# Turning attention probabilities with VectorE blocks and on-chip transfers instead of TensorE transposes, with the key projection reading its context columns in a permuted order

## The chip, the cores and the metric

The kernel runs on one core of a Trainium2 chip. The metric is the device time of one execution in microseconds (us), the median of a few runs. TensorE multiplies matrices, ScalarE (ACT) and VectorE (DVE) work on tiles element by element, GpSimd (POOL) does the same without access to PSUM, and SyncE (SP) issues the transfers. Each engine takes its own instructions in program order and waits on semaphores.

## The reference

Three residual blocks on x of 8 x 128 x 512: cross-attention to a context of 8 x 2048 x 512 with 16 heads of 64, a self-attention with Sinkhorn normalization, and a routed feed-forward layer of 8 experts. The change lies in the first block alone:

```python
q = jnp.einsum('btd,dhk->bthk', query, Wq) + bq
k = jnp.einsum('bsd,dhk->bshk', key, Wk) + bk
v = jnp.einsum('bsd,dhk->bshk', value, Wv) + bv
q = q * (1.0 / np.sqrt(DK)).astype(np.float32)
scores = jnp.einsum('bshk,bthk->bhts', k, q)
probs = jax.nn.softmax(scores, axis=-1)
attn = jnp.einsum('bhts,bshk->bthk', probs, v)
out = jnp.einsum('bthk,hkd->btd', attn, Wo) + bo
```

Here `key` and `value` are both the context, T is 128 and S is 2048.

## The kernel before

Float32 products are made from two rounded parts of each operand, a high and a low part (`_hi`, `_lo`), with three matmuls of the parts in place of one. The context of a batch lies turned in SBUF (`ctxT_hi`, `ctxT_lo`: 512 features on 4 x 128 partitions, 2048 columns). Each batch has 16 heads in four groups of four, and each head four steps (j = 0 to 3), so 64 steps a batch and 512 in all. In each step TensorE does one fill for the *next* group: in the first two heads of a group value fills (`v_fill`, L308, 24 matmuls of 256 columns), in the last two key fills (`k_fill`, L316, 12 matmuls of 512 columns with the key weights standing in the array and the columns of the context streaming). I call heads "value heads" and "key heads" after the fills in their steps. The last group of the last batch has no fills.

Between the fills goes the attention of the present group. In step j of head h TensorE first weighs the quarter before (`weigh`, L374: four matmuls of values by turned probabilities into `o_ps`), then turns the quarter j of the probabilities (`transpose`, L361: four 128 x 128 transposes against the identity into PSUM), and in step j = 1 also makes the scores of the next head (`score`, L346 and L350, eight matmuls). ScalarE copies the turned quarter into its high part (L467), VectorE subtracts that from PSUM to get the low part (L560, semaphore `pt_lo`, on which `weigh` waits). ScalarE also takes each fill out of PSUM (L434 for values, L439 for keys), VectorE makes its low part (L520, L527). Fills go to two PSUM banks in turn, so fill m waits for the low part of fill m - 2. VectorE's maximum of the scores (L535, `maxima`) comes in step 1, ScalarE's four exponentials (L448, `exp`) two by two in steps 2 and 3. There is one buffer for scores and one for probabilities.

The context of the next batch comes in toward the end of a batch: SP loads it in pieces of 128-byte runs into `ctx_stage` (L177), VectorE turns it in 32 x 32 blocks into `ctxT_raw` (L513), ScalarE makes the high part (L428) and GpSimd the low part (L271), one piece a step in steps 45 to 53. All transfers are issued from SP, in program order with their waits.

Of the kernel before, what the change touches and what calls it, by code (L numbers as in the profile page):

```python
# [58 lines left out]
def cross_attention(nc, ctx, wk_split, wv_split, q_split, bk, ident, o_parts, row_scale, shared, key_space, first, early, xo, x_bv, aw, used,  # L59
# [10 lines left out]
    NS, NW = 2, ST // 2  # L70
# [23 lines left out]
    with es:  # L94
# [3 lines left out]
        stage = sb("ctx_stage", [P, NS, DT, 8, 32], F32)  # L98
# [9 lines left out]
        probsT = sb("probsT", [P, 2, 4, 2, P], F32R)  # L108
# [9 lines left out]
        pT = ps("probsT_ps", [P, 4, P], F32)  # L118
        pO = ps("o_ps", [P, 512], F32)

        bias_in = sem("bias_in")
        ctx_in = [sem(f"ctx_in{n}") for n in range(NS)]
# [11 lines left out]
        transposed = sem("transposed")  # L134
# [17 lines left out]
        def turned_bank(alone, j):  # L152

            return pJ[:, 0, :].rearrange("p (k t) -> p k t", k=4) if alone and j % 2 else pT[:, :, :]
# [17 lines left out]

        def ctx_load(sp, b, w):
            rows = ctx[b, 2 * P * w:2 * P * w + 2 * P, :].rearrange("(c i) (t g j) -> g i t c j", i=32, g=4, j=32)
            for g in range(4):
                sp.dma_start(stage[32 * g:32 * g + 32, w % NS, :, :, :], rows[g]).then_inc(ctx_in[w % NS], 16)  # L177

        @block.sync
        def _(sp):  # L180
            def batch(b, last):
                if not last:
                    for w in range(NS):
                        ctx_load(sp, b + 1, w)
                for g in range(XG):
                    more = not (last and g == XG - 1)
                    for i in range(4):
                        h = 4 * g + i
                        if last and g == XG - 1:
                            early_loads(b, i)  # L190
                        for j in range(4):
                            for w in () if last else ctx_pairs(16 * g + 4 * i + j):
                                if w + NS < NW:
                                    sp.wait_ge(ctx_turned, NW * b + w + 1)
                                    ctx_load(sp, b + 1, w + NS)
                            if j == 1 and h > 0:
                                o_store(b, h - 1)
                            if j == 1 and more:

                                sp.wait_ge(scored, 16 * b + h + 1)  # L200
                                q_load(sp, b + 1 if g == 3 else b, (g + 1) % XG, i)
                        if i and not (last and g >= 2):
# [6 lines left out]
                o_store(b, XH - 1)  # L209
# [4 lines left out]
            def early_loads(b, i):  # L214
                if i == 0:
# [4 lines left out]
                    for n in range(2):  # L220
                        early.u_load(sp, o_parts, n)
                    sp.dma_start(early.xo[:, :, :], xo.rearrange("(a u) k d -> (u k) a d", u=2)).then_inc(early.xo_in, 16)
                    sp.wait_ge(scale_out, 16 * batches)
                    with nc.allow_non_contiguous_dma(reason="one number per token and head; the bias, once"):
                        sp.dma_start(early.rs[:, 0:B - 1, :], row_scale[0:B - 1].rearrange("b t h -> t b h")).then_inc(early.rs_in, 16)
                        sp.dma_start(early.xbv[:, :], x_bv.rearrange("(a u) k -> (u k) a", u=2)).then_inc(early.xo_in, 16)
                    for n in range(3):
                        sp.dma_start(early.w[:, n, :, :], aw[n].rearrange("(t p) d -> p t d", p=P)).then_inc(early.w_in, 16)
                if i >= 2:
# [5 lines left out]
            def o_store(b, h):  # L235
                sp.wait_ge(o_added, 16 * b + h + 2)
                sp.dma_start(o_parts[b, h, :, :], o_half[:, h % 2, :]).then_inc(o_out[h % 2], 16)
# [19 lines left out]
            wk_load(sp, 1, 1)  # L257
            for b in range(batches - 1):
                batch(b, False)
            batch(batches - 1, True)  # L260
# [5 lines left out]
        def _(pool):  # L266
# [6 lines left out]
            for b in range(2):  # L273
                early.add(nc, pool, b)
# [1727 lines left out]
```

## Time and profile before

| | |
|---|---|
| Median of 3 runs | 3085.53 us (3084.92 to 3088.68) |
| Profiled execution | 3084.0 us, span 3082.3 us |
| Stretch of the 7 full batches that I read | 200 to 2160 us of the span |
| Steps with a fill | 496 (31 groups of 16), and 16 in the last group without |

The span is the time from the first to the last instruction on the core; the 1.7 us around it stay outside the profile. A row of the timeline gives the start and the length of merged instructions; matmuls are pipelined, so what a group of them costs is read from its start to the start of the next row, and not from its length.

### The profile page before, as it was taken

What the parts mean: (1) busy time and instruction counts of PE and PEld (TensorE: products, weight loads), DVE (VectorE), ACT (ScalarE), POOL (GpSimd) and SP (SyncE); (2) the same over time, 40 slices, a digit from 0 to 9 for tenths busy, and PEclk for the clock granted to TensorE, in tenths of its full rate; (3) what the DMA queues carried; (4) which work ended last, traced back from release to release, by engine and by line L of the source; (5) the groups of instructions that cost most, each with busy time, mean ns of one, the idle gap of its engine ahead of it and who ended that gap; (6) DMA issues with size and microseconds to landing.
All of it is one profiled execution on the core that took longest, in us unless ns stands there. A gap on an engine that the chain in (4) does not pass through costs nothing. (4 is left out here: it accounts for less than half of the span.)

```text
span 3082.3 us, 55842 instructions
## 1 busy us (share of the span) xinstructions
PE 2922.8 (95%) x22926; PEld 2548.1 (83%) x22926; DVE 1637.8 (53%) x2574; ACT 1454.4 (47%) x2990; POOL 228.1 (7%) x128
## 2 busy tenths in 40 slices
PE   6899999999999999999999999999979969989997
PEld 5788888888888888888888888888854759879996
DVE  5455655665565556556555655665553475530001
ACT  3355655565555556556555655565552351111110
POOL 0000200020020002001000200010004020110001
PEclk9999999999999999999999999999999965689998
DMA  8411421142142114213211421221153010328651
GB/s 335 124 39 41 82 66 45 38 85 58 39 81 56 50 45 82 57 43 73 62 46 47 83 59 45 60 60 41 39 133 89 1 52 0 110 100 314 240 195 64
DMA packets 451989, 252.77 MB, mean 82 GB/s; under 512 B 253485, under 2 KB 401101, under 8 KB 451268
## 3 DMA queue, kind: packets, MB, share of 16 engines
q1 hardware_dynamic: 449924, 237.27, 28.6%
q10 hardware_dynamic: 576, 8.39, 0.6%
q0 software_dynamic: 1280, 4.20, 0.4%
q8 instruction: 147, 2.41, 0.3%
q14 instruction: 62, 0.51, 0.1%
HBM read 215.09 MB, written 34.70 MB: 81 GB/s over the span
## 5 line engine op out<-in xcount | busy, mean ns | idle before, releaser
L308 PE MATMUL fills<-wv_group,ctxT_hi 128*128 128x256 f32 x4096 | 776.8, 285 | 3.1 <-DMA wv_group<-wv_split 3.1
L316 PE MATMUL fills<-ctxT_hi,wk_pairs 128*128 128x512 f32 x2048 | 703.3, 405 | 0.8 <-DVE keys L527 0.8
L308 PEld LDWEIGHTS fills<-wv_group,ctxT_hi 128*128 128x128 f32 x4096 | 644.3, 189 | 26.1 <-issue 22.3
L527 DVE SCALAR_TENSOR_TENSOR keys<-fills,bk,keys 64x512 fp32r<-64x512 f32 x512 | 383.9, 750 | 389.4 <-ACT keys L439 385.7
L308 PE MATMUL fills<-wv_group,ctxT_lo 128*128 128x256 f32 x2048 | 571.3, 279 | 0.0
L439 ACT ACTIVATE keys<-fills,bk 64x512 fp32r<-64x512 f32 x512 | 350.5, 684 | 402.0 <-PE fills L316 398.8
L316 PEld LDWEIGHTS fills<-ctxT_hi,wk_pairs 128*128 128x128 f32 x2048 | 384.8, 188 | 101.8 <-issue 23.9
L316 PE MATMUL fills<-ctxT_lo,wk_pairs 128*128 128x512 f32 x1024 | 400.8, 391 | 0.0
L374 PE MATMUL o_ps<-probsT,values 128*128 128x256 f32 x2048 | 346.0, 291 | 47.7 <-DVE probsT L560 41.2
L308 PEld LDWEIGHTS fills<-wv_group,ctxT_lo 128*128 128x128 f32 x2048 | 386.7, 189 | 0.0
L560 DVE TENSOR_TENSOR probsT<-probsT_ps,probsT 128x512 fp32r<-128x512 f32 x504 | 347.2, 689 | 66.1 <-ACT probsT L467 58.3
L374 PEld LDWEIGHTS o_ps<-probsT,values 128*128 128x128 f32 x2048 | 285.5, 190 | 117.0 <-DVE probsT L560 109.2
L520 DVE TENSOR_TENSOR values<-fills,values 128x512 fp32r<-128x512 f32 x256 | 176.7, 690 | 367.8 <-ACT values L434 367.5
L434 ACT CAST values<-fills 128x512 fp32r<-128x512 f32 x256 | 150.4, 588 | 454.2 <-PE fills L308 454.2
L448 ACT ACTIVATE probs<-scores,neg_max 128x512 f32<-128x512 f32 x512 | 349.0, 691 | 13.0 <-DVE neg_max L535 10.8
L467 ACT CAST probsT<-probsT_ps 128x512 fp32r<-128x512 f32 x504 | 296.1, 587 | 97.1 <-PE probsT_ps L361 91.2
L361 PE MATMUL probsT_ps<-ident,probs 128*128 128x128 f32 x2016 | 303.0, 273 | 3.8 <-DVE keys L527 3.0
L535 DVE TENSOR_REDUCE neg_max<-scores 128x1 f32<-128x2048 f32 x128 | 292.4, 2284 | 14.8 <-PE scores L350 14.8
L271 POOL TENSOR_TENSOR ctxT_lo<-ctxT_raw,ctxT_hi 128x1024 fp32r<-128x1024 f32 x56 | 134.5, 2401 | 1887.6 <-ACT ctxT_hi L428 1887.6
L361 PEld LDWEIGHTS probsT_ps<-ident,probs 128*128 128x128 f32 x2016 | 233.7, 140 | 4.7 <-DVE keys L527 3.4
L316 PEld LDWEIGHTS fills<-ctxT_lo,wk_pairs 128*128 128x128 f32 x1024 | 193.2, 189 | 33.3
L1883 ACT ACTIVATE f_h<-f_ph,e_b1T 128x161 f32<-128x161 f32 x128 | 50.7, 396 | 223.9 <-PE f_ph L1843 223.8
(212 smaller groups left out, 2847.3 us busy)
## 6 DMA issues: line engine op xcount, KB each, us to landing
e_w<-in_L_ffn_W SPq DMA_DIRECT2D x64, 1024.0 KB, 9.0
wv_group<-wv_split SPq DMA_DIRECT2D x64, 512.0 KB, 4.8
wk_pairs<-wk_split SPq DMA_DIRECT2D x128, 256.0 KB, 3.3
ctx_stage<-in_ctx SPq DMA_DIRECT2D x224, 128.0 KB, 3.9
q<-q_split SPq DMA_DIRECT2D x256, 64.0 KB, 2.7
q_split<-p_qb SPq DMA_DIRECT2D x16, 512.0 KB, 8.3
o_parts<-o_half SPq DMA_DIRECT2D x128, 64.0 KB, 2.0
a_ua<-o_parts SPq DMA_DIRECT2D x32, 256.0 KB, 5.3
```

Source lines behind the costliest of these rows:

```text
L308: last = nc.tensor.matmul(pJ[:, bank[0], 256 * k:256 * k + 256], c[:, t, s:s + P], wv[:, w, t, :], start=t + n == 0, stop=t == DT - 1 and ...
L316: last = nc.tensor.matmul(pJ[:, bank[0], :], wk[:, p, w, t, :], c[:, t, 512 * j:512 * j + 512], start=t + n == 0, stop=t == DT - 1 and n == 2)
L361: last = nc.tensor.transpose(turned_bank(alone, j)[:, k, :], probs[:, P * (4 * j + k):P * (4 * j + k) + P], ident[:, :])
L374: last = nc.tensor.matmul(pO[:, 0:2 * P], values[:, g % 2, s, i, :], probsT[:, j % 2, k, :, :].rearrange("p n t -> p (n t)"), start=s == 0 ...
L434: nc.scalar.copy(values[:, g % 2, n:n + 2, :, 0:DK], pJ[:, bk_, :].rearrange("p (s h k) -> p s h k", s=2, h=4)).then_inc(fill_hi, 1)
L439: last = nc.scalar.activation(keys[hi_rows(j), x, 512 * j:512 * j + 512], pJ[DK * a:DK * a + DK, bk_, :], ACT.Identity, bias=bk_sb[hi_rows ...
L448: nc.scalar.activation(probs[:, 512 * c:512 * c + 512], pS[:, 512 * c:512 * c + 512], ACT.Exp, bias=neg_max[:, h % 2:h % 2 + 1], accum_out ...
L467: nc.scalar.copy(probsT[:, j % 2, :, 0, :], turned_bank(not more, j)).then_inc(pt_hi, 1)
L520: nc.vector.tensor_tensor(values[:, g % 2, n:n + 2, :, DK:2 * DK], pJ[:, bk_, :].rearrange("p (s h k) -> p s h k", s=2, h=4), values[:, g ...
L527: last = nc.vector.scalar_tensor_tensor(out=keys[lo_rows(j), x, 512 * j:512 * j + 512], in0=pJ[DK * a:DK * a + DK, bk_, :], scalar=bk_sb[h ...
L535: nc.vector.tensor_reduce(neg_max[:, h % 2:h % 2 + 1], pS[:, :], AX.X, ALU.max, negate=True).then_inc(maxed, 1)
L560: nc.vector.tensor_tensor(probsT[:, j % 2, :, 1, :], turned_bank(not more, j), probsT[:, j % 2, :, 0, :].bitcast(F32), ALU.subtract).then_ ...
```

## The change

**The turning.** The four TensorE transposes of a step and their PSUM bank go. VectorE turns half a head's probabilities (128 x 1024) in 32 x 32 blocks into `probs_turned` (`turn_probs`), twice a head. SP then issues four transfers from SBUF to SBUF (`probs_move`), each from 32 partitions to all 128 in runs of 1 KB, into one of two halves of `probsT`. ScalarE copies a quarter to the high part as before, now from SBUF (`probs_hi`), and GpSimd in place of VectorE subtracts it in place (`probs_lo`). `weigh` follows two steps after its quarter, not one, with two PSUM banks for the result.

**The order of the columns.** A block turned so lands on partition 4 j + a, where it came from column 32 a + j of its 128 columns. To match, the key fills stream the columns of the context permuted: the 512 columns of a matmul are read at a step of four columns (16 bytes), 32 at a time.

**The context.** Its 128-byte pieces are first moved from DRAM to DRAM in runs (`ctx_move`, three a head over the batch), then loaded in four large pairs in steps 45 to 48 and turned in place. **The order.** Exponentials go one, two, one to steps 1, 2 and 3. The store of the result and the early loads of the next stage are put at other steps of SP's queue.

```diff
+        def quarter(part, j):
+            return probsT[:, part, :, 4 * (j % 2):4 * (j % 2) + 4, :]
...
+        def probs_move(sp, n):
+            sp.wait_ge(probs_turned, n + 1)
+            if n >= 2:
+                sp.wait_ge(weighed, 2 * n - 2)
             for g in range(4):
+                sp.dma_start(probsT[:, raw_half(n), g, :, :].bitcast(F32), turned[32 * g:32 * g + 32, :, :, :]).then_inc(probs_in[n % 2], 16)
...
+            def probs_lo(k):
+                n, j = k // 2, k % 4
+                pool.wait_ge(pt_hi, k + 1)
+                nc.gpsimd.tensor_tensor(quarter(raw_half(n), j), quarter(raw_half(n), j).bitcast(F32), quarter(0, j).bitcast(F32),
+                                        ALU.subtract).then_inc(pt_lo, 1)
...
-                        last = nc.tensor.matmul(pJ[:, bank[0], :], wk[:, p, w, t, :], c[:, t, 512 * j:512 * j + 512],
+                        last = nc.tensor.matmul(pJ[:, bank[0], :], wk[:, p, w, t, :], c[:, t, 512 * j:512 * j + 512].rearrange("p (c j a) -> p c a j", c=4, j=32, a=4),
                                                 start=t + n == 0, stop=t == DT - 1 and n == 2)
...
-                for k in range(4):
-                    last = nc.tensor.transpose(turned_bank(alone, j)[:, k, :], probs[:, P * (4 * j + k):P * (4 * j + k) + P], ident[:, :])
-                last.then_inc(transposed, 1)
...
+                            if 64 * b + m >= 2:
+                                weigh(64 * b + m - 2)
...
-                                for c in ((), (), (0, 1), (2, 3))[j] if more else ((), (0, 1), (2,), (3,))[j]:
+                                for c in ((), (0,), (1, 2), (3,))[j] if more else ((), (0, 1, 2, 3), (), ())[j]:
                                     exp(b, h + 1, c)
...
+            def turn_probs(b, h, f):
+                n = 32 * b + 2 * h + f
+                dve.wait_ge(exped, 2 * n + 2)
+                if n:
+                    dve.wait_ge(probs_in[(n - 1) % 2], 64 * ((n - 1) // 2 + 1))
+                nc.vector.transpose(turned[:, :, :, :], probs[:, 1024 * f:1024 * f + 1024].rearrange("p (c a j) -> p a c j", c=8, a=4, j=32)
+                                    ).then_inc(probs_turned, 1)
```

TensorE, around the scores of a key head, before (`o_ps` is `weigh`, `probsT_ps` the transposes, `fills` the key fill):

```order
L374 MATMUL o_ps<-probsT,values 128x256 x4
L361 MATMUL probsT_ps<-ident,probs 128x128 x4
L346 MATMUL scores<-keys,q 128x512 x4
L350 MATMUL scores<-keys,q 128x512 x4
L316 MATMUL fills<-ctxT_hi,wk_pairs 128x512
```

and the same place now:

```order
L401 MATMUL scores<-keys,q 128x512 x4
L405 MATMUL scores<-keys,q 128x512 x4
L421 MATMUL o_ps<-probsT,values 128x256 x4
L371 MATMUL fills<-ctxT_hi,wk_pairs 128x512
```

The transposes are gone, and the scores now stand ahead of the weighing.

VectorE over a key head, steps 0 to 3, before (`keys` is the low part of a key fill, `neg_max` the maximum):

```order
L546 TENSOR_REDUCE total<-sums 128x1
L550 RECIPROCAL scale<-total 128x1
L527 SCALAR_TENSOR_TENSOR keys<-fills,bk,keys 64x512 x2
L560 TENSOR_TENSOR probsT<-probsT_ps,probsT 128x4x128
L535 TENSOR_REDUCE neg_max<-scores 128x1
L527 SCALAR_TENSOR_TENSOR keys<-fills,bk,keys 64x512 x2
L560 TENSOR_TENSOR probsT<-probsT_ps,probsT 128x4x128
L527 SCALAR_TENSOR_TENSOR keys<-fills,bk,keys 64x512 x2
```

and now:

```order
L601 TENSOR_REDUCE total<-sums 128x1
L605 RECIPROCAL scale<-total 128x1
L582 SCALAR_TENSOR_TENSOR keys<-fills,bk,keys 64x512 x2
L568 STREAM_TRANSPOSE probs_turned<-probs 128x1024
L596 TENSOR_TENSOR o_half<-o_copy 128x128
L590 TENSOR_REDUCE neg_max<-scores 128x1
L582 SCALAR_TENSOR_TENSOR keys<-fills,bk,keys 64x512 x2
L568 STREAM_TRANSPOSE probs_turned<-probs 128x1024
```

A turn of half a head now stands ahead of the maximum, and the sum of the head before (`o_half`) between them.

ScalarE over steps 0 to 2 of a key head, before (`probs` is the exponential, `x2` two instructions):

```order
L439 ACTIVATE keys<-fills,bk 64x512 x2
L467 CAST probsT<-probsT_ps 128x4x128
L439 ACTIVATE keys<-fills,bk 64x512 x2
L467 CAST probsT<-probsT_ps 128x4x128
L448 ACTIVATE probs,sums<-scores,neg_max 128x512 x2
L439 ACTIVATE keys<-fills,bk 64x512 x2
```

and now:

```order
L481 ACTIVATE keys<-fills,bk 64x512 x2
L504 CAST probsT<-probsT 128x4x128
L497 COPY o_copy<-o_ps 128x256
L490 ACTIVATE probs,sums<-scores,neg_max 128x512
L481 ACTIVATE keys<-fills,bk 64x512 x2
L504 CAST probsT<-probsT 128x4x128
```

The first exponential, which needs the maximum, now stands ahead of the eviction of the key fill of step 1, and the high part of the next quarter behind it.

## Rows read from the trace of the kernel before

**Rows 1.** The page, engines: busy us, share of the span, instructions.

```profile
PE 2922.8 (95%) x22926; PEld 2548.1 (83%) x22926; DVE 1637.8 (53%) x2574; ACT 1454.4 (47%) x2990; POOL 228.1 (7%) x128
```

**Rows 2.** Windows: length, busy us by engine, PEclk, DMA share, GB/s.

```profile
core 0: us, PE busy (x) PEld busy (x) DVE busy (x) ACT busy (x) POOL busy (x), PEclk, DMA share, GB/s
200.00:2160.00 1960.00, 1928.72 (x12850) 1675.55 (x12848) 1185.30 (x1657) 1114.54 (x2228) 134.47 (x56) 1.00 0.26 57
2264.00:2310.00 46.00, 28.65 (x159) 22.07 (x157) 22.67 (x35) 20.30 (x47) 4.75 (x2) 0.85 0.92 213
```

**Rows 3.** Timeline of TensorE, a step with a key fill: start us, length us.

```profile
1011.95 0.74 PE L374 MATMUL o_ps<-probsT,values 128*128 128x256 f32 x4
1012.53 0.60 PE L361 MATMUL probsT_ps<-ident,probs 128*128 128x128 f32 x4
1012.88 0.48 PE L316 MATMUL fills<-ctxT_hi,wk_pairs 128*128 128x512 f32 x1
...
1015.74 0.65 PE L374 MATMUL o_ps<-probsT,values 128*128 128x256 f32 x4
1016.22 0.60 PE L361 MATMUL probsT_ps<-ident,probs 128*128 128x128 f32 x4
```

**Rows 4.** Timeline of TensorE, the scores of successive heads.

```profile
1003.39 1.17 PE L346 MATMUL scores<-keys,q 128*128 128x512 f32 x4
...
1020.58 1.18 PE L346 MATMUL scores<-keys,q 128*128 128x512 f32 x4
1021.68 0.73 PE L350 MATMUL scores<-keys,q 64*128 64x512 f32 x4
1022.35 0.50 PE L316 MATMUL fills<-ctxT_hi,wk_pairs 128*128 128x512 f32 x1
...
1037.75 1.18 PE L346 MATMUL scores<-keys,q 128*128 128x512 f32 x4
1054.26 1.18 PE L346 MATMUL scores<-keys,q 128*128 128x512 f32 x4
...
1155.64 1.17 PE L346 MATMUL scores<-keys,q 128*128 128x512 f32 x4
1175.37 1.19 PE L346 MATMUL scores<-keys,q 128*128 128x512 f32 x4
```

**Rows 5.** Costliest groups: busy us, mean ns of one, idle before it.

```profile
L527 DVE SCALAR_TENSOR_TENSOR keys<-fills,bk,keys 64x512 fp32r<-64x512 f32 x512 | 383.9, 750 | 389.4 <-ACT keys L439 385.7
L439 ACT ACTIVATE keys<-fills,bk 64x512 fp32r<-64x512 f32 x512 | 350.5, 684 | 402.0 <-PE fills L316 398.8
L448 ACT ACTIVATE probs<-scores,neg_max 128x512 f32<-128x512 f32 x512 | 349.0, 691 | 13.0 <-DVE neg_max L535 10.8
L467 ACT CAST probsT<-probsT_ps 128x512 fp32r<-128x512 f32 x504 | 296.1, 587 | 97.1 <-PE probsT_ps L361 91.2
L535 DVE TENSOR_REDUCE neg_max<-scores 128x1 f32<-128x2048 f32 x128 | 292.4, 2284 | 14.8 <-PE scores L350 14.8
L271 POOL TENSOR_TENSOR ctxT_lo<-ctxT_raw,ctxT_hi 128x1024 fp32r<-128x1024 f32 x56 | 134.5, 2401 | 1887.6 <-ACT ctxT_hi L428 1887.6
```

**Rows 6.** Groups by shape, VectorE, ScalarE and GpSimd, same columns.

```profile
L513 DVE STREAM_TRANSPOSE ctxT_raw<-ctx_stage 128x1024 f32<-128x1024 f32 x56 | 69.7, 1244 | 36.8 <-DMA ctx_stage<-in_ctx 36.1
...
L428 ACT CAST ctxT_hi<-ctxT_raw 128x1024 fp32r<-128x1024 f32 x56 | 58.8, 1050 | 0.2
...
L541 DVE TENSOR_TENSOR o_half<-o_copy 128x128 f32<-128x128 f32 x128 | 37.6, 294 | 8.9 <-DMA o_parts<-o_half 7.4 <-ACT o_copy L455 1.2
...
L1248 POOL TENSOR_TENSOR c_la<-s_AT,s_ls 128x512 f32<-128x512 f32 x16 | 17.6, 1105 | 132.5 <-POOLq L1204 115.9 <-PE c_pLT L1259 16.5
```

**Rows 7.** Timeline of TensorE in the next stage: 16 matmuls of 512 columns.

```profile
2315.27 7.83 PE L967 MATMUL a_pB<-a_xo,a_xbv 128*128 128x512 f32 x16
```

**Rows 8.** Transfers: KB each and median us to landing; SP's issues, ns min/median/max.

```profile
wv_group<-wv_split SPq DMA_DIRECT2D x64, 512.0 KB, 4.8
...
ctx_stage<-in_ctx SPq DMA_DIRECT2D x224, 128.0 KB, 3.9
q<-q_split SPq DMA_DIRECT2D x256, 64.0 KB, 2.7
...
L177 SPq DMA_DIRECT2D ctx_stage<-in_ctx x224: 578/676/2809, 142.2 to 2013.1; - x112
```

**Rows 9.** Timeline of VectorE and ScalarE at the end of the last group.

```profile
2296.05 0.29 DVE L541 TENSOR_TENSOR o_half<-o_copy 128x128 f32<-128x128 f32 x1 [7.39 <-DMA o_parts<-o_half]
...
2302.04 0.70 ACT L448 ACTIVATE probs<-scores,neg_max 128x512 f32<-128x512 f32 x1
```

More of the change, by code:

```diff
@@ L181, in batch, with move_ctx @@
             def batch(b, last):
-                if not last:
-                    for w in range(NS):
-                        ctx_load(sp, b + 1, w)
+                def move_ctx(h, k):
+                    n = 3 * h + k
+                    if not last and n < 4 * NW:
+                        ctx_move(sp, b + 1, n)
                 for g in range(XG):
@@ L201, in batch @@
                                 q_load(sp, b + 1 if g == 3 else b, (g + 1) % XG, i)
+                            if j == 2 and 16 * b + h > 0:
+                                o_store(16 * b + h - 1)
+                            if j == 2 and h == XH - 1:
+                                scale_store(b)
+                            if j == 2 and not (last and h == XH - 1):
+                                probs_move(sp, 32 * b + 2 * h + 2)
+                                move_ctx(h, 2)
+                            if last and h == 4 and j == 3:
+                                early_scales(b)
+                            if not more:
+                                early_loads(b, i, j)
                         if i and not (last and g >= 2):
@@ L212, in batch, with early_scales, early_loads @@
                     sp.dma_start(row_scale[b, :, :], scale[:, :]).then_inc(scale_out, 16)
-            def early_loads(b, i):
-                if i == 0:
+            def early_scales(b):
+                sp.wait_ge(scale_out, 16 * batches)
+                with nc.allow_non_contiguous_dma(reason="one number per token and head; the bias, once"):
+                    sp.dma_start(early.rs[:, 0:B - 1, :], row_scale[0:B - 1].rearrange("b t h -> t b h")).then_inc(early.rs_in, 16)
+                    sp.dma_start(early.xbv[:, :], x_bv.rearrange("(a u) k -> (u k) a", u=2)).then_inc(early.xo_in, 16)
+            def early_loads(b, i, j):
+                if (i, j) == (0, 1):
                     sp.wait_ge(filled, PRO + PER * b + 16 * XG - 16)
@@ L219, in early_loads @@
                         sp.wait_ge(o_out[n], 128 * 2 + 16)
-                    for n in range(2):
-                        early.u_load(sp, o_parts, n)
+                    early.u_load(sp, o_parts, 0)
+                if (i, j) == (0, 2):
+                    early.u_load(sp, o_parts, 1)
+                if (i, j) == (1, 1):
                     sp.dma_start(early.xo[:, :, :], xo.rearrange("(a u) k d -> (u k) a d", u=2)).then_inc(early.xo_in, 16)
[L223 to L226, printed above, removed]
+                if (i, j) == (1, 2):
                     for n in range(3):
                         sp.dma_start(early.w[:, n, :, :], aw[n].rearrange("(t p) d -> p t d", p=P)).then_inc(early.w_in, 16)
-                if i >= 2:
+                if i >= 2 and j == 3:
                     sp.wait_ge(early.added, i - 1)
@@ L416, in _ @@
             batch(batches - 1, True)
+            weigh(64 * batches - 2)
+            weigh(64 * batches - 1)
         @block.scalar
@@ L500, in _ @@
             batch(batches - 1, True)
+            probs_hi(64 * batches - 1)
+            copy_o(XH * batches - 1)
         @block.vector
@@ L591, in _ @@
             batch(batches - 1, True)
+            add_o(XH * batches - 1)
 def chain(eng, done):
```

171 lines of the change are left out of this document (88 added, 83 removed).

## Prediction

> **What bounds the kernel now.** I read the page's engine table first: TensorE is busy for 95% of the span, no other engine for more than 53% [rows 1]. The windows then say where: in the 1960 us of the full batches TensorE is busy for 1929 us, at a granted clock of 1.00, with the transfer engines busy for 0.26 of the time [rows 2]. So every microsecond on TensorE's queue there counts, and the others have room as long as no wait reaches TensorE. The timeline gives the prices from start to start: in a step with a key fill the weighing takes 0.58 us (0.48 in the next step), the four transposes 0.35, the twelve key matmuls 2.86, so 0.238 each [rows 3]. The scores take 1.77. From score to score a key head lasts 17.18 us and a value head 16.51; a key head at the change of context 19.73 [rows 4].
>
> **What goes.** The transposes: 0.355 us a step, 1.42 a head, 496 steps with a fill, 176 us in all. The busy time of such a group would say more, since its instructions overlap; the starts don't. In a key head two of four weighings also start some 0.3 us late or long (1011.95 against the step's pace); with the operands made long before that should end. A key head of TensorE's work alone is then 1.77 + 4 x (0.48 + 2.86) = 15.13 us, a value head 16.51 - 1.42 = 15.09.
>
> **What is added off TensorE.** VectorE loses one subtraction a step and gets two turns of 128 x 1024 a head, 1.24 us each by the turn of the context [rows 6]. ScalarE's copy stays at 0.59 [rows 5]. GpSimd gets 512 subtractions of 128 x 512, 1.1 us each by a like one [rows 6], 1.2 by half of L271 [rows 5]: 0.6 ms of 3, no bound. SP gets eight issues a head for the probabilities and three for the context; at 0.68 us each [rows 8] 7.5 us of a head's 15, in which it also issues some 4 us as before. All these lie beside TensorE.
>
> **What is added on TensorE.** Here lies the price that decides. The key fills read their columns at a step of four. There are 3072 such matmuls, and no row of this trace shows a matmul, or another engine's large read, at such a step. From below it is free: 0.238 us. From above I take the slowest matmuls of 512 columns in the trace, 7.83 / 16 = 0.489 us [rows 7]; half the present speed would be 0.475. Which end is nearer? TensorE now takes 512 / 0.238 = 2.15 columns per ns and partition. 
>
> What the Trainium skill says: "SBUF — State Buffer", section "Door 1: The DMA port swizzle", notes that SBUF is read in lines of 16 bytes, that full speed needs at least two hits on a line, and that each access which crosses to a new line pays. By it every column here (four bytes, step 16) is a new line, so the free end is out; it gives no size for matmuls, and no run here shows it. By the row of contiguous columns alone the sum would be the first rival's, 3031.
>
> **The sum.** A key head: 1.77 + 4 x (0.48 + 5.28) = 24.81 us, 7.63 more than now. A value head: 1.42 less. A group of two and two: 12.4 more. Thirty-one groups: +385. The eight key fills ahead of the first group: 8 x 12 x (0.44 - 0.238) = +19. Change of context, seven times: GpSimd's 2.4 us now stands between subtractions on which TensorE waits. Below it costs nothing; above, 2.4 us in each of eight steps, 134 us; the row nearest to it is the key head that is 19.73 - 17.18 = 2.55 us longer there now for a like queue [rows 4], so I add that much again, +20 (rounded up). The last group of 46 us [rows 2] loses 7.4 us of waiting for a store behind early loads [rows 9], and gains a tail: two more turns and a move, 2.5 us of turning, 2.7 of issues, 3.9 to land [rows 6, 8], about 9; I set it to 0, between -7 and +9. In sum 3084 + 385 + 19 + 20 = **3508 us**, against the profiled execution's 3084.0; the median shown lies 1.5 us higher, which I leave. At 0.427 us a matmul it is 3467, at 0.475 3616, at 0.489 3659. The likeliest case's own range is 3440 to 3620.
>
> **Why the new waits stay hidden in it.** Follow a key head from the start of step 1 (0). ScalarE evicts the fill of step 0 (two of 0.68: 1.4), VectorE makes its low part (two of 0.75: 2.9), turns half a head (4.2), adds the result of the head before (4.5), takes the maximum (6.8). The first exponential ends at 7.5 [rows 5, 6]. Behind it in ScalarE's queue stands the eviction of step 1's fill, which TensorE ends at 1.77 + 0.48 + 5.28 = 7.53: no wait. The eviction ends at 8.9, the high part of quarter 1 at 9.5, GpSimd's low part at 10.7, and the weighing that needs it starts at step 3, at 13.3. In a value head the same line of work gives 8.7 against 8.5: level.
>
> **The rivals.**
>
> *The permuted read is free* (0.238 us; chance 25%). The chain above then shows: step 1's fill ends at 5.1, but its eviction still starts at 7.5, the low part of quarter 1 is there at 10.7, and step 3 would start at 1.77 + 2 x 3.34 = 8.45. TensorE waits 2.3 us, so a key head takes 17.4, 0.25 *more* than now; that is where most of the gain goes. A group: 2 x 0.25 - 2 x 1.42 = -2.34; 31 groups: -73; with the +20, 3031, range 2990 to 3075. For it speaks that nothing in the rows excludes it. It decides up to about 0.27 us a matmul, where a key head costs what the value heads and the context leave.
>
> *A part of the price* (0.30 to 0.38; 10%). At 0.36: fill 4.32, no wait, key head 20.97, group +4.7, in sum 3084 + 147 + 12 + 20 = 3263; the case spans 3130 to 3300.
>
> *The transfers come too late* (15%). There is one buffer of turned blocks, so half a head needs a turn (1.24), four issues (2.2 to 2.7) and 2.7 to 3.9 us of landing before the next turn: 6.1 to 7.8 us [rows 6, 8], against 7.5 us in a value head and 12.4 in a slowed key head. Behind a load of values (4.8 us, two at a time) one of them is later still. If half a head takes 8.5 us, a value head takes 17 and loses 1.9: 62 value heads, +118. With the slow read that is 3626 (10%), with the free one 3150 (5%).
>
> **How the numbers follow.** Slow read 50%, slow with late transfers 10%, part 10%, free 25%, free with late transfers 5%. A change of 0.2%, 6 us, is about what a measurement of this kernel can tell. Only the free read ends below 3079, in nine of ten of its cases; with the thin band around no change that gives faster 0.22, within it 0.04, slower 0.74. The range that leaves out no more than two in ten must take in most of the free case and the slow one with the upper prices: 3010 to 3640.
>
> **What would show it.** In the changed trace, from start to start: 0.43 to 0.475 us for each key matmul and unchanged value matmuls; key heads of 24 to 26 us from score to score, value heads of 15 to 15.5; no wait of TensorE over 0.5 us before a weighing outside the change of context. If the key matmuls keep 0.238, the forecast is wrong at its root, and waits of some 2 us before the weighing of step 3 in key heads would show the first rival. If value heads are longer than 16.5 us and the turns wait for transfers, it is the third.

## The result, and the profile after

The changed kernel takes 3640.27 us (median of four runs, 3638.30 to 3641.01) against 3085.89 for the kernel before: a ratio of 1.179, interval 1.177 to 1.181, so slower by 554 us. The forecast was 3508, slower, with a range of 3010 to 3640.

The page of the changed kernel (its engine table: busy us, share of the span, instructions; then groups: busy us, mean ns of one, idle before it; then a transfer with its size and us to landing) answers to [rows 1, 5]:

```profile
span 3638.6 us, 53247 instructions
PE 3417.4 (94%) x20878; PEld 2423.6 (67%) x20878; DVE 1617.8 (44%) x2318; ACT 1452.5 (40%) x2990; POOL 881.7 (24%) x640
...
L371 PE MATMUL fills<-ctxT_hi,wk_pairs 128*128 128x512 f32 x2048 | 1168.0, 638 | 0.0
L311 POOL TENSOR_TENSOR probsT<-probsT 128x512 fp32r<-128x512 f32 x512 | 657.9, 1286 | 1943.9 <-ACT probsT L504 1943.9
...
L421 PE MATMUL o_ps<-probsT,values 128*128 128x256 f32 x2048 | 365.8, 302 | 108.5 <-POOL probsT L311 107.4
...
L568 DVE STREAM_TRANSPOSE probs_turned<-probs 128x1024 f32<-128x1024 f32 x256 | 317.9, 1242 | 80.0 <-DMA probsT<-probs_turned 44.5
...
probsT<-probs_turned SPq DMA_DIRECT2D x1024, 128.0 KB, 2.7
```

TensorE runs 2048 instructions fewer than in [rows 1] and is busy for 495 us more. The share of 94% hides that: TensorE is as full as before, with slower work. The windows (columns as in [rows 2]) say the same of the full batches and single out the last group:

```profile
200.00:2700.00 2500.00, 2428.80 (x11223) 1596.07 (x11221) 1194.13 (x1463) 1141.72 (x2284) 731.80 (x524) 0.99 0.46 107
2790.00:2850.00 60.00, 32.01 (x100) 19.75 (x99) 22.30 (x27) 22.14 (x52) 20.50 (x16) 0.68 0.65 179
```

The granted clock is 0.99 in the full batches, against 1.00 before, so over the heads between context changes the clock is no part of the loss; at the changes it is, as the experiments show. The timeline of TensorE through one key head shows what is. It answers to [rows 3, 4]:

```profile
1225.04 1.12 PE L401 MATMUL scores<-keys,q 128*128 128x512 f32 x4
1226.09 0.73 PE L405 MATMUL scores<-keys,q 64*128 64x512 f32 x4
1226.75 0.74 PE L421 MATMUL o_ps<-probsT,values 128*128 128x256 f32 x4
1227.33 0.62 PE L371 MATMUL fills<-ctxT_hi,wk_pairs 128*128 128x512 f32 x1
1227.77 0.64 PE L371 MATMUL fills<-ctxT_lo,wk_pairs 128*128 128x512 f32 x1
1228.23 1.10 PE L371 MATMUL fills<-ctxT_hi,wk_pairs 128*128 128x512 f32 x2
1229.15 0.64 PE L371 MATMUL fills<-ctxT_lo,wk_pairs 128*128 128x512 f32 x1
...
1232.84 0.67 PE L421 MATMUL o_ps<-probsT,values 128*128 128x256 f32 x4
1233.35 0.62 PE L371 MATMUL fills<-ctxT_hi,wk_pairs 128*128 128x512 f32 x1
...
1250.89 1.11 PE L401 MATMUL scores<-keys,q 128*128 128x512 f32 x4
...
1273.96 1.08 PE L401 MATMUL scores<-keys,q 128*128 128x512 f32 x4
1289.10 1.08 PE L401 MATMUL scores<-keys,q 128*128 128x512 f32 x4
```

Read starts, not lengths: the lengths of pipelined matmuls overlap. Twelve key matmuls take 5.51 us from 1227.33 to 1232.84, so 0.46 each against 0.238 before. The key head lasts 25.85 us from score to score (forecast 24.81), the value head from 1273.96 to 1289.10 lasts 15.14 (forecast 15.09). The head between them (23.07) has one value step, since the scores stand in step 1; with its counterpart of 17.9 us a group makes 82.0. No row here carries a wait in brackets: from 1225 to 1289 TensorE is kept waiting once, for 0.2 us (at 1282.55). The weighing from 1232.84 to 1233.35 costs 0.51 us for four matmuls, as before, though its operand now comes in runs of 32 columns.

Set against each other from first score to last, the two traces account for the whole loss of 556 us between the profiled spans (3082.3 and 3638.6):

| place | before | after | loss | forecast |
|---|---|---|---|---|
| up to the first score | 133.5 | 149.2 | +16 | +19 |
| 31 groups of two key and two value heads | 67.5 in a usual one | 82.0 in a usual one | +444 | +385 |
| context change, seven times | 3.6 extra | 13.3 extra | +68 | +20 |
| from the first score of the last group to the end | 830.2 | 858.4 | +28 | 0 |

The +444 is what lies between the first score and that of the last group (2118.6 us before, 2631.0 after) without the next row's +68; 31 usual groups alone would be +449.

### The profile page after: what moved, and what is told of

Read it like the earlier page. It is cut to its first block and busy times, and to the rows that moved or that the text cites. A ratio compares the mean times of both kernels' runs of the same rounds, so it can differ in the third digit from the quotient of the medians.

```text
span 3638.6 us, 53247 instructions
## 1 busy us (share of the span) xinstructions
PE 3417.4 (94%) x20878; PEld 2423.6 (67%) x20878; DVE 1617.8 (44%) x2318; ACT 1452.5 (40%) x2990; POOL 881.7 (24%) x640
## 5 line engine op out<-in xcount | busy, mean ns | idle before, releaser
L371 PE MATMUL fills<-ctxT_hi,wk_pairs 128*128 128x512 f32 x2048 | 1168.0, 638 | 0.0
L311 POOL TENSOR_TENSOR probsT<-probsT 128x512 fp32r<-128x512 f32 x512 | 657.9, 1286 | 1943.9 <-ACT probsT L504 1943.9
L371 PEld LDWEIGHTS fills<-ctxT_hi,wk_pairs 128*128 128x128 f32 x2048 | 420.8, 205 | 455.6 <-issue 455.6
L371 PE MATMUL fills<-ctxT_lo,wk_pairs 128*128 128x512 f32 x1024 | 656.0, 641 | 0.0
L421 PEld LDWEIGHTS o_ps<-probsT,values 128*128 128x128 f32 x2048 | 305.7, 198 | 271.7 <-POOL probsT L311 139.6
L421 PE MATMUL o_ps<-probsT,values 128*128 128x256 f32 x2048 | 365.8, 302 | 108.5 <-POOL probsT L311 107.4
L568 DVE STREAM_TRANSPOSE probs_turned<-probs 128x1024 f32<-128x1024 f32 x256 | 317.9, 1242 | 80.0 <-DMA probsT<-probs_turned 44.5
L504 ACT CAST probsT<-probsT 128x512 fp32r<-128x512 f32 x512 | 316.5, 619 | 48.8 <-DMA probsT<-probs_turned 40.6
L401 PE MATMUL scores<-keys,q 128*128 128x512 f32 x512 | 142.9, 401 | 3.0 <-DVE keys L582 3.0
L1899 PE MATMUL f_ph<-e_xe,e_w 128*128 128x161 f32 x1024 | 143.3, 299 | 0.9 <-PEq L1482 0.9
```

What stands on the lines that cost most here:

```text
L311: nc.gpsimd.tensor_tensor(quarter(raw_half(n), j), quarter(raw_half(n), j).bitcast(F32), quarter(0, j).bitcast(F32), ALU.subtract).then_in ...
L371: last = nc.tensor.matmul(pJ[:, bank[0], :], wk[:, p, w, t, :], c[:, t, 512 * j:512 * j + 512].rearrange("p (c j a) -> p c a j", c=4, j=32 ...
L421: last = nc.tensor.matmul(pO[:, h % 2, 0:2 * P], values[:, g % 2, s, i, :], probsT[:, 0:raw + 1:raw, :, 4 * (j % 2) + c, :], start=s == 0, ...
L504: nc.scalar.copy(quarter(0, j), quarter(raw_half(n), j).bitcast(F32)).then_inc(pt_hi, 1)
L568: nc.vector.transpose(turned[:, :, :, :], probs[:, 1024 * f:1024 * f + 1024].rearrange("p (c a j) -> p a c j", c=8, a=4, j=32)).then_inc(p ...
```

## The experiments

The theory was that of the forecast: TensorE reads its moving operand at half speed when the columns lie at a step, and this alone makes the loss. Its rivals were that the turn, the transfers and the waits behind them cost a good part of it, and, within the theory, that the price depends on how far the step reaches. Beside the experiments the kernel before took 3084.1 to 3085.5 us.

**Key fills read in a row.** Only the view of the context's columns in the key fills is put back.

```diff
-    c[:, t, 512 * j:512 * j + 512].rearrange("p (c j a) -> p c a j", c=4, j=32, a=4),
+    c[:, t, 512 * j:512 * j + 512],
```

> The changed kernel, but the key fills read their columns in a row as before the change; the order of keys then does not match that of the values, so the output is not the reference's. Theory (the step of four columns is the loss): key matmuls start 0.238 us apart again instead of 0.46, key heads come down from 25.9 to about 17.4 us with a wait of about 2.3 us before the weighing of step 3, value heads stay at 15.1; in sum about 3095 us (31 groups x 17.0 and 16 in the prologue less than 3640). Rival (TensorE is held up by the transfers or GpSimd's subtraction, and the longer matmuls only fill waiting time): 3400 to 3640, with waits before the weighing in place of the matmul time.

Measured: 3192.38 us (one run). The key matmuls are back at 0.23 us, and 448 of the 554 us are gone. But the time stays 108 us above that of the kernel before, and 97 above the 3095 that the theory gave: key heads take 17.8 to 20.7 us and the three heads of a context change 62 to 65, and TensorE waits 285 us for GpSimd's probabilities instead of 107. So the theory's main part holds, and a second loss lies under the first, which the slow read had covered.

**A step of two and a step of eight.** The same view with other factors, two in the first kernel and eight in the second; the order of the keys no longer matches that of the values.

```diff
-    .rearrange("p (c j a) -> p c a j", c=4, j=32, a=4),
+    .rearrange("p (c j a) -> p c a j", c=4, j=64, a=2),
+    .rearrange("p (c j a) -> p c a j", c=2, j=32, a=8),
```

> As the changed kernel, but the key fills read at a step of two columns (8 bytes); the order of keys does not match, so the output is not the reference's. Theory (two neighbouring columns come with one access of 16 bytes): 0.238 us a key matmul, about 3095 us, as with columns in a row. Rival (every read that is not in a row is slow): 0.46 us, about 3640. In between: 0.30 to 0.38, 3130 to 3300.

> As the changed kernel, but at a step of eight columns (32 bytes); the output is not the reference's. Theory (one access a column, however far apart): 0.46 us a key matmul, 3640 us. Rival (the price grows with the step): over 0.5 us and over 3750.

Measured: 3613.93 us at a step of two, 3549.56 at eight (one run each). The timelines of TensorE, first at two, then at eight (differences of starts):

```profile
711.80 1.09 PE L371 MATMUL fills<-ctxT_hi,wk_pairs 128*128 128x512 f32 x2
712.70 0.64 PE L371 MATMUL fills<-ctxT_lo,wk_pairs 128*128 128x512 f32 x1
713.15 1.10 PE L371 MATMUL fills<-ctxT_hi,wk_pairs 128*128 128x512 f32 x2
```

```profile
724.01 1.04 PE L371 MATMUL fills<-ctxT_hi,wk_pairs 128*128 128x512 f32 x2
724.88 0.61 PE L371 MATMUL fills<-ctxT_lo,wk_pairs 128*128 128x512 f32 x1
725.31 0.61 PE L371 MATMUL fills<-ctxT_hi,wk_pairs 128*128 128x512 f32 x1
```

0.45 us each at two, 0.43 at eight, 0.46 at four. The expectation that two neighbouring columns come with one access (0.238 us at a step of two) is refuted. So it matters that there is a step, and hardly how long it is; the longest is a little cheaper, for which no reason was found.

**The kernel before, with the step alone.** The same view in the old kernel, with its transposes and waits.

> The kernel before with one edit: its key fills read the context's columns at a step of four, which permutes the keys against the values, so that the output is another. It prices the read by itself, with the old transposes and waits around it. The read adds 48 x 0.23 = 11.0 us to a key head of 17.2 us where nothing hides it, and 7 to 8 us where the 3.4 us of waits of that head go under it: 62 such heads and 8 fills of the first context give 3085 + 62 x 7.6 + 20 = 3575 us by the second, 3790 by the first. If a key head of before holds more slack than that, under 3500.

Measured: 3745.43 us (one run), 660 more than the kernel before. Key heads take 27.5 us instead of 17.2, so 10.3 of the 11.0 us arrive in the time: the old waits of the key head hid only 0.7. It is between the two expectations, near the higher. A key matmul takes 0.46 us here too, with the transfer engines busy for 0.20 of the time and not 0.46 as in the changed kernel, so the transfers are no part of that price. Under the slow read it also prices all else that the change does: 3640 against 3745, a gain of 105 us, which the read buries.

**The turn makes the permutation.** The key fills read in a row, and VectorE's turn reads the probabilities at a step of four instead; nothing is left out.

```diff
-    nc.vector.transpose(turned[...], probs[...].rearrange("p (c a j) -> p a c j", c=8, a=4, j=32)
+    nc.vector.transpose(turned[...], probs[...].rearrange("p (c j a) -> p a c j", c=8, a=4, j=32)
```

> The permutation moved from the key fills to VectorE's turn, which now reads the probabilities at a step of four columns; nothing is left out. If VectorE's read at the step costs nothing (the turn stays at 1.24 us): key heads 17.4, about 3095 us, still slower than or level with 3086. If it halves VectorE's speed (2.3 to 2.5 us a turn): the turn stands ahead of the maximum and the first exponential, so key heads 18.6 and value heads 16.4, about 3250. Rival (the loss is not the read of the key fills): near 3640 in both.

Measured: 3304.0 us, ratio 1.071 (1.069 to 1.073). Its page and its timeline in a key head:

```profile
L568 DVE STREAM_TRANSPOSE probs_turned<-probs 128x1024 f32<-128x1024 f32 x256 | 522.3, 2040 | 82.1 <-DMA probsT<-probs_turned 48.2
```

```profile
1228.14 1.51 DVE L582 SCALAR_TENSOR_TENSOR keys<-fills,bk,keys 64x512 fp32r<-64x512 f32 x2 [3.09 <-ACT keys L481]
...
1229.68 2.02 DVE L568 STREAM_TRANSPOSE probs_turned<-probs 128x1024 f32<-128x1024 f32 x1
...
1231.60 0.27 DVE L596 TENSOR_TENSOR o_half<-o_copy 128x128 f32<-128x128 f32 x1
...
1231.90 2.29 DVE L590 TENSOR_REDUCE neg_max<-scores 128x1 f32<-128x2048 f32 x1
...
1234.23 0.69 ACT L490 ACTIVATE probs<-scores,neg_max 128x512 f32<-128x512 f32 x1 [4.93 <-DVE neg_max L590]
...
1235.03 1.37 ACT L481 ACTIVATE keys<-fills,bk 64x512 fp32r<-64x512 f32 x2
1236.43 0.62 ACT L504 CAST probsT<-probsT 128x512 fp32r<-128x512 f32 x1
...
1237.12 1.27 POOL L311 TENSOR_TENSOR probsT<-probsT 128x512 fp32r<-128x512 f32 x1 [7.14 <-ACT probsT L504]
...
1238.44 0.75 PE L421 MATMUL o_ps<-probsT,values 128*128 128x256 f32 x4 [3.55 <-POOL probsT L311]
```

A turn now takes 2.04 us instead of 1.24, less than the 2.3 to 2.5 of the second expectation, and yet the time lies 54 us above its 3250. The chain shows why that costs: VectorE works in order, so the turn stands ahead of the maximum; ScalarE works in order, so its exponential, which waits for the maximum, stands ahead of the high part of the next probabilities (1236.43); and the weighing ends up 3.55 us late. The probabilities it lacks lay there in time: the other quarter of the same transfer was split at 1228.00. This is the chain that the forecast followed for the first rival, with its wait at the same weighing (2.3 us there).

**The order changed.** On the kernel just described: the second turn of a head goes to the front of VectorE's step 0, the maxima go ahead of `add_o`, and the exponentials stand at steps 2 and 3.

```diff
-    for c in ((), (0,), (1, 2), (3,))[j] if more ...
+    for c in ((), (), (0, 1), (2, 3))[j] if more ...
...
+    if j == 0:
+        turn_probs(b, h, 1)
+        row_sum(b, h)
+    if j == (1 if more else 0) and (more or i < 3):
+        maxima(b, h + 1)
     if j == 1 and 16 * b + h:
         add_o(16 * b + h - 1)
-    if j == 0:
-        row_sum(b, h)
...
-    if j == 0:
-        turn_probs(b, h, 1)
```

> As the kernel in which VectorE's turn reads at a step (3304 us), but with VectorE's order changed: the second turn of a head comes first in its step 0, ahead of the row's sum and of the fill's low half, the maxima of the next head come ahead of add_o, and ScalarE's exponentials stand at steps 2 and 3 (two each) instead of one, two and one at steps 1 to 3. The theory: what is left of the loss once the key fills read in a row is a chain on in-order engines in the key heads (fill's low half 1.51, turn 2.02, add_o 0.27, maxima 2.29 us on VectorE, and on ScalarE an exponential that waits for it ahead of the next probabilities), which ends in a wait of 3.55 us before a weighing. If so, the waits for GpSimd's probabilities fall from 365 us to under 120, key heads from 20.1 to 15.5-16.5 us, and the time to about 3080 (3040 to 3130), as fast as the kernel before. Rival: it is the transfers themselves (issue 2.5 us, landing 2.7 us after it, behind the weighing that frees the buffer); then the wait stays wherever the turn stands, key heads stay over 19 us and the time over 3250.

Measured: 2923.32 us, ratio 0.947 (0.946 to 0.949): 381 us less than with the old order and faster than the kernel before. The waits for GpSimd's probabilities fall from 365 to 102 us, key heads from 20.1 to 15.3, value heads from 15.7 to 14.7, the context change from 65.2 to 54.3 for three heads. The mechanism is the expected one; the gain is larger than I expected (3040 to 3130), as I had counted the key heads alone. The transfers are not the limit.

**The exponentials make the permutation.** ScalarE reads the scores in PSUM at a step of four and writes the probabilities in the order in which the turn reads them in a row; first in the old order, then in the new.

```diff
-    nc.scalar.activation(probs[...], pS[...], ACT.Exp,
+    nc.scalar.activation(probs[...].rearrange("p (c a j) -> p c a j", c=4, a=4, j=32),
+                         pS[...].rearrange("p (c j a) -> p c a j", c=4, j=32, a=4), ACT.Exp,
```

> The permutation moved once more: into the exponentials, which read the scores in PSUM at a step of four and write the probabilities in the order that VectorE's turn takes in a row; key fills read in a row. If an inner step costs ScalarE nothing (the theory's weaker form: only a read from SBUF by TensorE and VectorE is slowed), an exponential stays at 0.69 us, a turn goes back to 1.24, and the time is about 3190, that of the kernel whose key fills alone were put back. If ScalarE is slowed as VectorE was (by 0.8 us per 1024 columns), an exponential takes 1.1 us, and the time is 3230 to 3300.

> Both: exponentials that read at a step of four, and the order with the early turn. With 0.8 us less of VectorE's time per turn, key heads of 15.1-16 us and context changes of 60 us for three heads, the time is 3020 to 3070 if ScalarE reads at a step for nothing, which beats the kernel before (3085); 3080 to 3150 if its exponentials take 1.1 us. If the transfers are the limit, over 3200.

Measured: 3193.28 us, ratio 1.035 (1.033 to 1.036), in the old order, and **2908.86 us, ratio 0.943 (0.942 to 0.945)**, in the new, under the 3020 to 3070 expected. The page of the second:

```profile
L568 DVE STREAM_TRANSPOSE probs_turned<-probs 128x1024 f32<-128x1024 f32 x256 | 318.1, 1242 | 233.5 <-DMA probsT<-probs_turned 137.2
L490 ACT ACTIVATE probs<-scores,neg_max 128x512 f32<-128x512 f32 x512 | 347.9, 688 | 12.4 <-DVE neg_max L590 9.2
```

The exponential takes 0.688 us at a step, and 0.691 in a row in [rows 5]: the permutation costs nothing there. The idle time that the exponentials spend on the maxima falls from 430 us (in the old order) to 9. The old-order kernel agrees with that of the first experiment to 1 us, as it should if the permutation is free (its own runs spread from 3188 to 3207). The last kernel is the fastest of the study, 176 us under the one before.

Not all that the order brings is waiting. The engine tables of the pages, and a window of 1800 us of the full batches, first in the old order, then in the new (columns as in [rows 1, 2]):

```profile
PE 2806.7 (88%) x20878; PEld 2415.4 (75%) x20878; DVE 1614.6 (50%) x2318; ACT 1445.4 (45%) x2990; POOL 883.0 (28%) x640
200.00:2000.00 1800.00, 1599.45 (x9607) 1362.99 (x9605) 1016.62 (x1248) 968.40 (x1951) 626.56 (x448) 0.94 0.55 128
...
PE 2696.8 (93%) x20878; PEld 2331.2 (80%) x20878; DVE 1605.8 (55%) x2318; ACT 1441.6 (50%) x2990; POOL 885.1 (30%) x640
200.00:2000.00 1800.00, 1740.25 (x11121) 1492.44 (x11121) 1169.56 (x1445) 1117.68 (x2258) 728.90 (x519) 1.00 0.62 147
```

TensorE's waits for GpSimd's probabilities fall by 185 us (284.6 to 99.2), and its busy time by 110 us for the same instructions, as the granted clock is 1.00 and no longer 0.94. The lower clock goes with the waits in these runs; it was not varied by itself.

**The new order, with the slow read.** The changed kernel with the order above and nothing else.

> The changed kernel as it was, key fills reading at a step of four, with the order of the early turn alone. If the read sets the key head (48 key matmuls of 0.46 us and the rest of the head, 3.7 us: 25.8 us against the 25.85 measured), key heads stay at 25.5-26 us, and only the waits of the context change (10 us in a batch) and the last group go: 3540 to 3600 us, against 3640. Rival: the chain of VectorE and ScalarE is a part of the 25.85 us as well; then key heads fall under 24.5 us and the time under 3500.

Measured: 3569.36 us, ratio 1.157 (1.155 to 1.159). Key heads stay at 25.8 us, value heads fall to 14.7. So in a key head of the changed kernel the read is the bound, and the order is not. And the price of the read is the same from another side: 3569 here against 2909 with the exponential's permutation is 660 us, as in the kernel before with the step alone.

**Who lengthens the context change.** In the changed kernel the three heads of a context change take 69.4 us (mean of seven), 13.3 more than such heads elsewhere (23.1, 15.1 and 17.9). Its timeline there, GpSimd, then TensorE:

```profile
1106.51 2.35 POOL L317 TENSOR_TENSOR ctxT_lo<-ctxT_raw,ctxT_hi 128x1024 fp32r<-128x1024 f32 x1 [3.37 <-ACT ctxT_hi L470]
1108.82 1.27 POOL L311 TENSOR_TENSOR probsT<-probsT 128x512 fp32r<-128x512 f32 x1
```

```profile
1099.54 0.75 PE L421 MATMUL o_ps<-probsT,values 128*128 128x256 f32 x4 [1.11 <-POOL probsT L311]
1103.19 0.74 PE L421 MATMUL o_ps<-probsT,values 128*128 128x256 f32 x4 [0.16 <-POOL probsT L311]
1110.14 1.22 PE L421 MATMUL o_ps<-probsT,values 128*128 128x256 f32 x4 [3.47 <-POOL probsT L311]
```

The third wait ends with GpSimd's 1.27 us, which stood behind 2.35 us for the context, which itself had waited 3.37 us for ScalarE. Both engines are on the chain. The window of these three heads, and one right behind the third wait:

```profile
1073.30:1143.10 69.80, 60.74 (x314) 44.85 (x313) 37.62 (x42) 33.55 (x63) 33.99 (x20) 0.93 0.50 137
1110.00:1116.00 6.00, 5.86 (x29) 5.86 (x30) 0.65 (x1) 0.91 (x3) 3.65 (x3) 0.54 0.39 87
```

TensorE waits 9.0 us in them for GpSimd's probabilities. Behind the longest wait the granted clock is 0.54 (1110 to 1116; of its two levels, 2.4 and 1.2 GHz, mostly the lower), and the value fill there takes 4.81 us where the next takes 2.74; over the three heads it is 0.93. So some 4 of the 13.3 us are TensorE's own work at the lower clock, by an estimate from what the waits leave (13.3 - 9.0).

One experiment shortens GpSimd's part (the low half of the next contexts becomes a fill with zeros, 0.96 us), one adds the new order to that:

```diff
-    nc.gpsimd.tensor_tensor(ctx_lo[:, :, pair_cols(w)], ctx_raw[...], ctx_hi[...], ALU.subtract)
+    nc.gpsimd.memset(ctx_lo[:, :, pair_cols(w)].bitcast(F32), 0.0)
```

> The changed kernel with GpSimd's subtraction for the next context's low half (2.4 us for 128 x 1024) replaced by a fill with zeros, so that the low half of seven contexts is left out of the result. It asks who makes the context change 10 us longer than predicted in each batch. If it is GpSimd, which alternates that subtraction with the probabilities' (2.4 and 1.3 us in a step of 3.3 us), and a fill takes half as long or less, the three heads of the change fall from 69.8 us by 6 to 10 and the run to about 3570-3600 us. If it is the order of VectorE and ScalarE (turn of the context ahead of add_o and maxima), they stay within 2 us and the time over 3620.

> The changed kernel, key fills at a step of four, with the early turn and with the fill of zeros in place of GpSimd's subtraction for the low half of seven contexts (that half is left out of the result). Alone, the early turn took the three heads of the context change from 69.8 to 62.5 us and the fill of zeros to 64.5; the same heads elsewhere take 55.2 with the early turn. If the two causes add, the three heads take 56 to 58 us and the run 3520 to 3540; if both cut the same wait, they stay over 61 and the time over 3555.

Measured: 3599.21 and 3534.01 us (one run each); the three heads take 63.1 us and 57.4 (means of seven). The new order alone takes them to 62.6. So the shorter fill of GpSimd (0.96 us for 2.39) brings 6.3 us, the order of the other two 6.9, of which such heads elsewhere gain 0.9 as well (56.1 to 55.2), and both together 12.1: two causes, which nearly add. What is left is 2.2 us more than such heads elsewhere.

**The low half of the context on two engines.** On the fastest kernel: GpSimd makes two tiles of four, VectorE the other two one step later, and a value fill waits for both.

```diff
+    for w in () if last else ctx_pairs(m, 2):
+        lo_ctx_rest(b, w)        # VectorE, behind fill_lo_vk of the same step
...
+    pe.wait_ge(ctx_lo_rest, NW * (seq // XG - 1) + 4 * i + j + 1)
```

> The fastest version so far (exponentials at a step of four, early turn, 2909 us) with the low half of the next context made by two engines: GpSimd two of the four tiles of a piece (1.2 us instead of 2.4), VectorE the other two one step later (0.6-0.7 us). If GpSimd alone makes the context change long there (54.5 us for three heads against 44.7 elsewhere), the heads fall to 46-49 us and the time by 7 x 6 to 8 to about 2860 (2850 to 2870). If VectorE, with 3.8 us of work in a step of 3.7, becomes late in its turn, the time stays within 15 us of 2909.

Measured: 3076.35 us, ratio 0.997 (0.996 to 0.998): 167 us worse than without it, neither of the two expectations. Its waits of TensorE (total us, times, longest):

```profile
PE fills L364 <- DVE ctxT_lo L566: 145.3, 56, 4.3
PE o_ps L423 <- POOL probsT L312: 61.7, 81, 5.2
```

The waits for GpSimd fell as meant, from 99 to 62 us. But the 56 fills that need a new piece of context now wait 2.6 us each for VectorE. VectorE makes its part behind the low half of the previous fill, and that needs the previous fill to be finished and evicted. So no fill can start before the one ahead has gone through ScalarE and VectorE: the three heads take 77.7 us in place of 53.7. VectorE's half also takes 1.14 us where I expected 0.6 to 0.7, but the wait is twice that long, and by the order of the instructions it is the tie that TensorE waits for. An order with VectorE's part ahead of the fill's low half was not tried.

## Why the prediction was right, point by point

**The key matmul.** Right in kind: a step in TensorE's moving operand makes it about twice as slow. It was sized at 0.44 us and measures 0.46. 48 of them (0.459 for 0.44) make 0.92 us of a key head, 57 us over 62 key heads; that is nearly all of the difference between 385 and 444. Half the present speed (0.475) was the better guide than one column per cycle of the lower clock (0.427); the granted clock in these stretches is 0.99, so that clock is not at work. My reason, a reader that gets the next column with the same access, fits the steps of two, four and eight, at none of which the next column is used; but nothing else tests it, and it does not say why a step of eight is cheaper, so it is argued and not shown.

The rule in "SBUF — State Buffer", section "Door 1: The DMA port swizzle", of the Trainium skill (lines of 16 bytes, full speed with two hits on a line) pointed to the right side at a step of four, where 0.46 us was measured. The same note goes on to call a stride free up to four fp32, and that points to the wrong side. At a step of two, eight bytes, two hits fall on each line, and the matmul should have run at full speed by it; it takes 0.45 us, against 0.23 in a row. Here the measurement decides against the rule for TensorE's operand.

**The transposes and the value head.** Right: 15.14 us against 15.09. Not all of it is TensorE's work, as I had it: the new order brings a value head to 14.67.

**The new waits in a key head.** Right: there are none. ScalarE's exponential ends at 1232.75, 7.7 us behind the scores' start at 1225.04 (forecast 7.5), and the eviction behind it (1233.06) waits for TensorE's fill, not for the exponential:

```profile
1228.28 1.25 DVE L568 STREAM_TRANSPOSE probs_turned<-probs 128x1024 f32<-128x1024 f32 x1
...
1229.73 2.29 DVE L590 TENSOR_REDUCE neg_max<-scores 128x1 f32<-128x2048 f32 x1
...
1232.06 0.69 ACT L490 ACTIVATE probs<-scores,neg_max 128x512 f32<-128x512 f32 x1 [4.16 <-DVE neg_max L590]
...
1233.06 1.37 ACT L481 ACTIVATE keys<-fills,bk 64x512 fp32r<-64x512 f32 x2 [0.22 <-PE fills L371]
```

**The context change.** Mis-sized: +20 in the sum, +68 measured. I had given GpSimd's 2.4 us the price of a like queue before, 2.55 us at each change. But the queue is not like: GpSimd alternates it with 1.3 us for the probabilities, 3.7 us in a step that lasts 3.8 on average (15.14 / 4), and it starts behind ScalarE's part, which stands behind VectorE's. The runs put some 6 us of a change on GpSimd and 6 on the order of the other two. That TensorE waits 9.0 us in a change, and that its own work then slows (granted clock 0.93 over the three heads), was not in the sum.

**The last group.** Mis-sized: 0 in the sum, between -7 and +9, and +28 measured, 27 of them ahead of the next stage. There is no fill left to hide the way of half a head. VectorE's and ScalarE's timeline after the last score:

```profile
2836.86 1.25 DVE L568 STREAM_TRANSPOSE probs_turned<-probs 128x1024 f32<-128x1024 f32 x1 [3.04 <-DMA probsT<-probs_turned]
...
2847.57 1.14 ACT L504 CAST probsT<-probsT 128x512 fp32r<-128x512 f32 x2 [6.69 <-DMA probsT<-probs_turned]
2847.64 1.25 DVE L568 STREAM_TRANSPOSE probs_turned<-probs 128x1024 f32<-128x1024 f32 x1 [8.74 <-DMA probsT<-probs_turned]
```

A half head goes from its turn (2836.86) to ScalarE (2847.57) in 10.7 us. That is the longest of nine; the others land 5.8 to 8.3 us behind the start of their turn, much as forecast (6.1 to 7.8 for turn, issues and landing). What I had wrong is that I charged it once: it comes several times, as the next turn waits for the one buffer. This is the third rival, in the only stretch where it came near. The early loads fill the queue there (DMA share 0.65); that these, and not the landing itself, make the 10.7 us was not tried. The granted clock there is 0.68, against 0.85 in [rows 2], so a part of the +28 is TensorE's slower work; how much was not measured.

**The rivals.** The first, a free read, was wrong at its root, but the first experiment makes it true: 3192 us, not 3031. Its wait before the weighing was there, and larger: key heads of 17.8 to 20.7 us instead of 17.4, and a context change that loses 15 us instead of 3. The fall of the granted clock with such waits (0.95 from 200 to 2000 us of the first experiment) was not in its sum. So even then the kernel would have been slower, and the 0.22 for faster was too high. The late transfers stayed away from the full batches: of the 44.5 us that the turns wait for them in the changed kernel, 27.3 are in the last group.

The time lies 20 us above the likeliest case's own range (3440 to 3620) and 0.3 us above the upper end of the whole one. The sum of the misses is 59 + 48 + 28 - 3 = 132 us, the difference between 3508 and 3640. The direction and the main mechanism came by the argument; that the time falls on the upper end of the range is luck, since the range went up to 3640 for dearer matmuls or late transfers, and over half of the 132 us comes from the context changes and the last group.

## What to carry to other kernels

A permutation is priced by the engine that reads at the step, so it belongs to the engine that reads it for nothing: here 512 exponentials out of PSUM at 0.69 us either way, not 3072 matmuls at twice their time. Where engines work in order, what feeds a transfer goes to the front of its engine's step, and what waits for a late result goes behind what doesn't; that alone was worth 284 us here (some 110 of them in TensorE's own work, whose clock was higher without the waits), more than the 176 of the transposes that the change removed, but with the slow read still on TensorE it brought only 71. And before giving an engine a share of someone else's work, look at what it is queued behind: 1.1 us of work per piece cost 24 us per context, since it tied each fill to the eviction of the one ahead.

## What the runs showed of the hardware

- TensorE with a moving operand of 512 columns of four bytes: 0.23 us in a row, 0.45 at a step of two, 0.46 at four, 0.43 at eight. Runs of 32 columns with gaps between them cost next to nothing: a weighing takes 0.51 us for four matmuls against 0.48 to 0.58 before.
- VectorE's turn of 128 x 1024: 1.24 us in a row, 2.04 when it reads at a step of four.
- ScalarE's exponential of 128 x 512 out of PSUM: 0.69 us in a row and at a step of four.
- The price of the read was 660 us in the kernel before and 660 in the changed one with the new order, but 448 in the changed one as it was: the same slow read hid 212 us of waits, and of work at a lower clock, there.
- TensorE's granted clock over 200 to 2000 us: 0.99 to 1.00 in the kernels that keep TensorE busy, 0.94 to 0.95 in those where it waits for probabilities in most key heads. Right behind a wait of 3.5 us it was 0.54 for 6 us.
